# Four of sixteen state products moved from GpSimd to VectorE in a layered attention and state-space kernel

## The diff under test

For states 5, 8, 11 and 14 of a layer, VectorE computes the product with B itself, right in front of the scan, and signals it on a semaphore of its own, `u_made`. GpSimd skips these four. `made(u, own)` counts how many of the units before u belong to VectorE (own) or to GpSimd. The queue that loads the rows of B waits for both counts before it writes a buffer again. The product waits for the same things as GpSimd's did: the buffer summed, and the row of B there.

```diff
+        OWN = (5, 8, 11, 14)
+
+        def made(u, own):
+            e, n = divmod(u, NS)
+            k = e * len(OWN) + sum(1 for j in OWN if j < n)
+            return k if own else u - k
...
                 if c >= 2:
-                    sp.wait_ge(u_driven, 2 * (c - 1))
+                    sp.wait_ge(u_driven, made(2 * (c - 1), False))
+                    if made(2 * (c - 1), True):
+                        sp.wait_ge(u_made, made(2 * (c - 1), True))
...
             def u_scan(e, l, n, u, half):
-                if half == 0:
-                    dve.wait_ge(u_driven, u + 1)
+                if half == 0 and n in OWN:
+                    c = u // 2
+                    dve.wait_ge(u_summed, u - NR + 1)
+                    dve.wait_ge(b_in[c % 2], 16 * (c // 2 + 1))
+                    dve.tensor_tensor(state[u % NR][:], inp[e % 2][:], over_halves(brow[c % 2][:, u % 2, :]),
+                                      ALU.mult).then_inc(u_made, 1)
+                    dve.wait_ge(u_made, made(u + 1, True))
+                elif half == 0:
+                    dve.wait_ge(u_driven, made(u + 1, False))
                 dve.wait_ge(u_decay, HF * u + half + 1)
...
                 if e > 1:
-                    dve.wait_ge(u_driven, NS * (e - 1))
+                    dve.wait_ge(u_driven, made(NS * (e - 1), False))
...
             def u_drive(e, l, n, u, half):
-                if half:
+                if half or n in OWN:
                     return
```

More of the change, by code:

```diff
@@ L326, in layered_block_kernel @@
         u_driven = sem("u_driven")
+        u_made = sem("u_made")
         u_decay = sem("u_decay")
```

## What the kernel has to compute

```python
N = 16                                   # states per feature
def ssm(xc, wx, a_log, dskip):
    proj = xc @ wx
    delta = jax.nn.softplus(proj[..., :D])
    Bi = proj[..., D:D + N]
    Ci = proj[..., D + N:]
    A = -jnp.exp(a_log)
    a_bar = jnp.exp(delta[..., None] * A)
    b_bar = delta[..., None] * Bi[:, :, None, :]
    def step(h, inp):
        a, bb, xt, ct = inp
        h = a * h + bb * xt[..., None]
        y = jnp.sum(h * ct[:, None, :], axis=-1) + dskip * xt
        return (h, y)
```

## Baseline

| | us | share of the span |
|---|---|---|
| median of 3 runs | 10,928.61 (10,922.45 to 10,936.6) | |
| profiled execution, its own time | 10,939.41 | |
| its span | 10,937.6 | |
| TensorE matmul busy | 9,034.4 | 83% |
| VectorE busy | 7,616.4 | 70% |
| GpSimd busy | 7,467.6 | 68% |
| ScalarE busy | 5,227.9 | 48% |
| chain that ended last: TensorE / not shown / GpSimd / VectorE | | 27% / 24% / 22% / 11% |
| of that chain, GpSimd L1278 / L1266 | | 12% / 10% |

### Its profile

How to read it: one execution, slowest core, us unless ns; L and a number is a source line. 1 busy time by engine, 2 the same in 40 slices (tenths; PEclk the granted TensorE clock), 3 DMA queues, 4 the chain that set the end, 5 groups by cost and what they waited for, 6 DMA issues and landing times.

```text
span 10937.6 us, 87643 instructions
## 1 busy us (share of the span) xinstructions
PE 9034.4 (83%) x29328; PEld 3744.9 (34%) x29328; DVE 7616.4 (70%) x8163; ACT 5227.9 (48%) x7939; POOL 7467.6 (68%) x3087
## 2 busy tenths in 40 slices
PE   5788888888888888888888888888888888888876
PEld 2333333333333333333333333333333333333322
DVE  2577776777777777767776767777777777677764
ACT  2445445544445454445454455454455444454542
POOL 0576677776777676777776777767676767776785
PEclk8899999999999999999999999999999999999988
DMA  2333333233332333332333332333332333323321
GB/s 45 85 91 92 97 93 101 83 94 88 97 97 91 88 94 92 99 95 87 90 95 93 95 99 86 93 90 97 95 93 85 99 86 101 93 89 90 95 93 66
DMA packets 394324, 993.41 MB, mean 91 GB/s; under 512 B 49848, under 2 KB 184688, under 8 KB 393840
## 3 DMA queue, kind: packets, MB, share of 16 engines
q1 hardware_dynamic: 393872, 987.80, 31.3%
HBM read 909.53 MB, written 78.12 MB: 90 GB/s over the span
## 4 chain that ended last, share of the span: by engine, by line
PE 27%; issue 24%; POOL 22%; DVE 11%; DMA 7%; ACT 7%; SPq 2%; POOLq 0%; DVEq 0%; ACTq 0%
POOL state L1278 12%; POOL state L1266 10%; PE hb L601 6%; PE yb L619 5%; PE mb L601 5%; DMA brow<-bc_rows 5%; PE hb L830 3%; DVE state L1068 2%; PE hb L606 2%; PE hb L707 2%; DVE resid L1117 1%; DMA qk_parts<-parts 1%; DVE parts L1187 1%; DMA crow<-bc_rows 1%; DVE delta L1104 1%
## 5 line engine op out<-in xcount | busy, mean ns | idle before, releaser
L1278 POOL TENSOR_TENSOR state<-inp,brow 128x1024 f32<-128x1024 f32 x1536 | 3835.5, 2497 | 1769.5 <-PE yb L619 892.2
L1266 POOL TENSOR_TENSOR state<-state,crow 128x1024 f32<-128x1024 f32 x1536 | 3720.1, 2422 | 1645.9 <-DVE state L1068 1636.9
L1068 DVE TENSOR_TENSOR_SCAN state<-dk,state 128x512 f32<-128x512 f32 x3072 | 3612.6, 1209 | 998.8 <-ACT dk L858 651.6
L858 ACT ACTIVATE dk<-delta,aneg 128x511 f32<-128x511 f32 x3072 | 2090.7, 688 | 2621.1 <-DVE state L1068 2615.3
L619 PE MATMUL yb<-state,ident 128*128 128x512 f32 x6144 | 3249.7, 640 | 111.7 <-POOL state L1266 111.7
L619 PEld LDWEIGHTS yb<-state,ident 128*128 128x128 f32 x6144 | 1165.3, 203 | 1431.8 <-issue 1216.0
L1193 DVE TENSOR_REDUCE mx<-hb 128x1 f32<-128x128 f32 (+3 forms) x2048 | 842.2, 479 | 379.5 <-PE hb L765 372.3
L601 PE MATMUL mb<-xn,win 128*128 128x512 f32 x1536 | 772.2, 626 | 226.6 <-ACT delta L880 121.1
L763 PE MATMUL hb<-kst,qst 96*128 96x128 bf16 (+3 forms) x2048 | 554.0, 332 | 407.2 <-DMA kst<-qk_parts 309.2
L784 PE MATMUL hb<-qst,kst 128*128 128x512 bf16 (+3 forms) x2048 | 543.3, 319 | 352.8 <-ACT prob L1004 341.8
L1004 ACT ACTIVATE prob<-hb 128x512 f32<-128x512 f32 (+1 forms) x1408 | 714.2, 552 | 152.3 <-PE hb L786 138.6
(11 more groups left out here) (158 smaller groups left out, 10183.2 us busy)
## 6 DMA issues: line engine op xcount, KB each, us to landing
brow<-bc_rows SPq DMA_DIRECT2D x768, 512.0 KB, 3.7
crow<-bc_rows SPq DMA_DIRECT2D x768, 512.0 KB, 4.5
qst<-qk_parts SPq DMA_DIRECT2D x192, 256.0 KB, 9.3
qk_parts<-parts SPq DMA_DIRECT2D x32, 1152.0 KB, 4.8
parts<-in_L_attn_x_dram SPq DMA_DIRECT2D x32, 512.0 KB, 5.4
x_by_feature<-hxn SPq DMA_DIRECT2D x32, 512.0 KB, 2.7
hxn<-x_by_feature SPq DMA_DIRECT2D x32, 512.0 KB, 6.0
out_dram<-prob SPq DMA_DIRECT2D x32, 512.0 KB, 4.2
```

The source lines that it names most:

```text
L858: act.activation(dk[:, half, 1:T], delta[e % 2][:, half, 1:T], ACT.Exp, scale=aneg[:, l, half, n:n + 1]).then_inc(u_decay, 1)
L1068: dve.tensor_tensor_scan(v, dk[:, half, :], v, 0.0, ALU.mult, ALU.add).then_inc(u_scanned, 1)
L1266: pool.tensor_tensor(v[:], v[:], over_halves(crow[c % 2][:, u % 2, :]), ALU.mult).then_inc(u_weighed, 1)
L1278: pool.tensor_tensor(state[u % NR][:], inp[e % 2][:], over_halves(brow[c % 2][:, u % 2, :]), ALU.mult).then_inc(u_driven, 1)
```

## A guess before measuring

The prediction took no single engine as full, with TensorE, VectorE and GpSimd tied in a ring; 10,929 - 150 (GpSimd's relief) + 200 (VectorE's added work) gave near 10,980 us, range 10,740 to 11,240 us.

## Timing with the edit

Run time went up by 3.0%.

| | before | after |
|---|---|---|
| median, us | 10,931.81 (4 runs) | 11,257.83 (4 runs) |
| ratio, 95% interval | | 1.0304 (1.0286 to 1.0322) |
| profiled execution, its own time / its span | 10,939.41 / 10,937.6 | 11,279.85 / 11,277.8 |
| TensorE busy | 9,034.4 | 9,143.6 |
| VectorE busy | 7,616.4 | 7,979.8 |

The kernel is 326 us slower, about 10 us for each sequence. First VectorE's groups by form (busy us, mean ns | idle before). L1080 is the new product, L1123 and L1198 are the two lines of the earlier trace rows, and L1136 is the sum of `resid` and `hxn`.

The account below looks back on a forecast made before the run.

Parts of the forecast that it names:

- The product's price: VectorE's moved products with B: about 2.1 us each, halfway between 1.21 and 3.05 us, 806 us of added work in all.
- GpSimd's relief, 150 us: Moving 384 products off GpSimd saves a third of the 456 us that TensorE's sum and the scan wait for it.
- VectorE's work reaching the end, a quarter of 806 us, 200 us: Of VectorE's added products, a quarter lies on the path, through ScalarE's decay waiting for scans and TensorE for exponentials: 200 us.
- States 5 and 8, which fall among maxima and convolution, named as the place of the loss: Products of these states fall among row maxima and convolution, where VectorE is busy 19.8 of 20 us; no separate size.
- The way to the other side: GpSimd's products with B as a bound worth 330 us: L1278 products bound the kernel: 330 us off, some 100 us lost on VectorE, about 10,700 us; chance of faster 0.34.

## Afterwards

### Why the direction was right and the size wrong

**The main cause.** The change takes a load off GpSimd that is worth 387 us and puts one on VectorE that costs about 700 us. Of these 700, 569 us are gone when an instruction of 1.20 us that neither waits for GpSimd nor holds it up stands in the product's place. So most of the loss is the two engines meeting over operands in SBUF. Five kernels of nearly the same schedule show it, beside which the kernel before took 10,932 to 10,936 us each time:

| what makes the products of states 5, 8, 11, 14 | us | step |
|---|---|---|
| GpSimd (the kernel before) | 10,935 | |
| nobody | 10,548 | -387 |
| nobody, a one-operand reduction of 1.20 us on VectorE in their place | 10,679 | +130 |
| VectorE, two SBUF operands, no load waits for it | 11,248 | +569 |
| VectorE, as changed | 11,258 | +10, within the intervals |

VectorE's product of 128x1024 takes 1.2 us when it begins before GpSimd's instruction does. When GpSimd's instruction is already running, the product stands until that one ends: with 2.29 us of it left the product took 3.37 us. GpSimd waits in the same way: an instruction that begins during the product mostly takes 3.1 to 3.4 us instead of 2.34, and 2.35 to 2.37 when it begins during the reduction. In the kernel with two operands the 384 products took 864 us (2.25 us each), in that with the reduction 462 us (1.20 us each), which is 402 us more on VectorE. GpSimd was busy 207 us more (6,745 against 6,538 us) with the same instructions, and ScalarE's decay waited 2,705 us for the scans instead of 2,358. How the 569 us part between these is shown by no run. The Trainium skill, in "SBUF — State Buffer", section "SBUF: two separate sides", calls this an exclusive lock: of a VectorE instruction with two SBUF inputs and a GpSimd instruction that reads SBUF, the one that starts first holds the shared ports for its whole length. The cases above agree with that, whichever engine came first. Some longer waits of VectorE don't, and they stand in the last section.

One part of the loss is not held apart. TensorE's mean granted clock (1 is full speed) was lower in each slower kernel: 0.935 with nobody making the products, 0.929 with the reduction, 0.918 before, 0.915 without the tie and 0.909 as changed. TensorE's busy time rose by 209 us from the first of these to the kernel without the tie (8,901 to 9,110 us). It makes the same matmuls in both, so an estimate of what the clock can account for is at most these 209 of the 700 us. No run shows how much of that reached the end.

Point by point:

- *The product's price.* The prediction took 2.1 us, halfway between 1.21 and 3.05 us, and 806 us in all. The profile shows 2.09 us and 801 us. The number is right and the reason for it isn't, so part of that is luck. The 1.21 us were read as GpSimd standing still. In 31 of those 32 cases a GpSimd instruction began during VectorE's and took 3.26 us: VectorE had only come first. The 2.09 us are no typical length either, but the mean of 187 products of 1.2 us and 197 longer ones, 101 of them over 3 us.
- *GpSimd's relief, 150 us.* It was read from who waits for GpSimd in the list of waits: 112 us of TensorE, 344 us of the scan, a third of them. This term was too small by 237 us: with the products left out altogether the kernel took 10,548 us, 387 us less. What the list of waits doesn't count is VectorE's own waiting for GpSimd, which shows as busy time: VectorE was busy 368 us less in that kernel (7,248 against 7,616 us) with the same work. How much of the 387 us came that way is not shown.
- *VectorE's work reaching the end, a quarter of 806 us, 200 us.* This is the step that failed most. Against the kernel without the products, the products on VectorE cost 700 us, four fifths of their 864 us of busy time in that pair of kernels; added on top of GpSimd's full work, 867 us of them cost 498 us. A quarter comes near only for work that doesn't meet GpSimd: with a reduction of 1.2 us in each place the kernel lost 130 us, 28% of the reductions' 462 us. The prediction saw that the engines wait for each other, but it put this wait into the price of the product alone. That GpSimd is held up in turn it left at nothing, and the part of the longer product that reaches the end it took to be no larger than that of any other work.
- *States 5 and 8, which fall among maxima and convolution, named as the place of the loss.* Wrong for state 8. In the changed kernel 91 of its 96 products took 1.2 us, and the kernel with state 8 alone on VectorE took 10,902 us, 0.9972 (0.9960 to 0.9984) of before. GpSimd was at work there too, but VectorE came first in 92 of 96 cases, and GpSimd's next instruction took 0.9 us longer. Of the products of states 5 and 14, 65 of 96 each met a GpSimd instruction that was already running, and took mostly 3.0 to 3.4 us. What state 5 costs by itself no run shows.
- *The way to the other side: GpSimd's products with B as a bound worth 330 us.* The relief was of that size, 387 us. Its second half, that the moved product would cost some 100 us in VectorE's idle time, comes near for the reduction (130 us) and not for the product (about 700 us).

The sum had been 10,929 - 150 + 200. With the measured steps it is 10,935 - 387 + 130 + 569, which gives 11,247 us, and the measured time is 11,258. The loss, 326 us, is about six times the 50 us of the forecast, and the time lies just over the upper end of the range, 11,240. The direction was right with some luck: the relief was 237 us too small and the cost 500 us, so that the two errors cancelled in part. The sign hung on a difference of two terms of which neither held.

A late transfer was followed too, and isn't the cause. In the changed kernel the attention waits 135 us for the row maxima, as their transfer stands behind a load that waits for VectorE's product of state 11. With the maxima put first that wait is gone, and the kernel took 11,250 us, ratio 1.0290 (1.0274 to 1.0305). The new tie between the loads and VectorE isn't it either: without it the kernel took 11,248 us.

### What to carry to other kernels

A product with two SBUF operands that goes from GpSimd to VectorE keeps its meetings with GpSimd. Price it by the rows in which VectorE's instruction of that form meets GpSimd at work, look at which engine begins first, and count what GpSimd loses in turn. A place where VectorE's instruction begins first is a cheap one. The Trainium skill says in "Perfetto Trace Analysis", section "Optimizing Scalar/DVE Operations", that moving operations between these two might not help. Here all four states lost 3%, and state 8 alone, where VectorE mostly begins first, gained 0.3%. And a saving isn't bounded by the list of direct waits: leave the work out in one run and put a stand-in of known length in its place in another, and the two terms are told apart.

### What the runs showed of the hardware

- A VectorE instruction that meets GpSimd shows the wait as busy time, not as idle. The same sum of `resid` and `hxn`, 128x1024, took 5.65 us on average before and 2.42 after, and the longest product of the changed kernel 7.9 us.
- VectorE can be passed over more than once by GpSimd instructions that follow each other. In 25 of the 32 cases before, that sum began in the last tenth of a microsecond or so of a GpSimd instruction, and two more GpSimd instructions of the usual 2.34 us came before it. Here the one behind began 0.06 us after the sum and still went first, so that the rule quoted above, that the first to start gets the ports, doesn't hold in these cases. Why is open:

```profile
5437.73 5.78 DVE L1117 TENSOR_TENSOR resid<-resid,hxn 128x1024 f32<-128x1024 f32 x1
```

```profile
5435.48 2.34 POOL L1278 TENSOR_TENSOR state<-inp,brow 128x1024 f32<-128x1024 f32 x1
5437.79 2.34 POOL L1266 TENSOR_TENSOR state<-state,crow 128x1024 f32<-128x1024 f32 x1
5440.10 2.33 POOL L1278 TENSOR_TENSOR state<-inp,brow 128x1024 f32<-128x1024 f32 x1
```

- A VectorE reduction of 128x1024 from SBUF to one value for each partition took 1.19 to 1.21 us in all 384 cases, 247 of which began while a GpSimd instruction ran. The scan, with one operand in PSUM, took 1.19 to 1.23 us in all 3,072. Neither waited for GpSimd.
- One SBUF operand alone is no sure sign of that. VectorE's multiplication and addition of a 128x512 tile with one value for each partition (the convolution's first step) took 0.54 us in the kernel before where no GpSimd instruction was running at its start, and up to 1.69 us, 1.57 on average, in 92 cases where one was.
- A wait of 4.2 us for each sequence, plain in the list of waits, was worth next to nothing once removed: 11,250 against 11,258 us.
